# First attention of a two-layer block: keys times normalised rows, Wv once per batch

## The edit

No values are computed per token. Per batch, the keys of each half are multiplied by the normalised rows `xn` (not yet scaled and shifted) and added into the whole of bank 7, 256 channels of rows by 256 channels of keys. At the end of the batch's first phase ScalarE copies these sums out with the scale of the modulation into `kxT`, TensorE multiplies them by Wv, and VectorE masks the product and adds the part of the shift: the shift row times Wv (computed once at the start of the batch), masked, times the sum of the keys. The sums of the keys come from an accumulating output of the VectorE operation that makes `kT`, in place of two columns of ones beside the values. Left out below are the semaphore counts of the constants, the shape of the tile of values, and the declarations of names.

```diff
-        v_tok = sb("v_tok", [P, 2, GT, K, P + 2], on=l0)
+        kxT = sb("kxT", [P, K, C], on=l0)
+        shift_wide = sb("shift_wide", [P, K, P], on=l0)
+        shift_kv = sb("shift_kv", [P, K, P], on=l0)
+        k_parts, k_sum = sb("k_parts", [P, K, GB], on=l0), sb("k_sum", [P, K], on=l0)
...
-        v_ready, v_made, kt_ready, kt_made, kv_added = sem("v_ready"), sem("v_made"), sem("kt_ready"), sem("kt_made"), sem("kv_added")
+        kx_ready, kx_made, kt_ready, kt_made, kv_added = sem("kx_ready"), sem("kx_made"), sem("kt_ready"), sem("kt_made"), sem("kv_added")
...
-                        act.wait_ge(v_ready, K * g + c + 1)
-                        nc.scalar.activation(v_tok[:, u, 2 * c:2 * c + 2, :, 0:P], bank[5][:].rearrange("p (a k c) -> p a k c", a=2, k=K), ACT.Copy).then_inc(v_made, 1)
...
+                act.wait_ge(kv_added, b + 1)
+                for k in range(K):
+                    nc.scalar.activation(kxT[:, k], bank[7][:, k * C:(k + 1) * C], ACT.Copy, scale=mod_col[:, 0, 1, k, b:b + 1]).then_inc(kx_made, 1)
...
+                nc.vector.tensor_copy(shift_wide[:], mod_col[:, 0, 0, :, b:b + 1].to_broadcast([P, K, P])).then_inc(kvx_made, 1)
...
-                        nc.vector.scalar_tensor_tensor(kT[:, c], uqk[:, 1], 0.0, mqk[:, 1], ALU.max, ALU.add).then_inc(qkp_made, 1)
+                        nc.vector.scalar_tensor_tensor(kT[:, c], uqk[:, 1], 0.0, mqk[:, 1], ALU.max, ALU.add, accum_out=k_parts[:, c, i:i + 1]).then_inc(qkp_made, 1)
...
+                        if (i, c) == (0, 1):
+                            dve.wait_ge(kx_ready, 2 * b + 1)
+                            nc.vector.tensor_tensor(shift_kv[:], bank[5][:, 0:K * P].rearrange("p (k c) -> p k c", k=K),
+                                                    head_mask[:].rearrange("p (o c) -> p o c", o=1).to_broadcast([P, K, P]), ALU.mult).then_inc(kvx_made, 1)
...
-                dve.wait_ge(kv_added, b + 1)
+                mask = head_mask[:].rearrange("p (o c) -> p o c", o=1).to_broadcast([P, K, P])
+                from_bank = bank[5][:, 0:K * P].rearrange("p (k c) -> p k c", k=K)
+                nc.vector.tensor_reduce(k_sum[:], k_parts[:], AX.X, ALU.add).then_inc(kvx_made, 1)
+                dve.wait_ge(kvx_made, KV_STEPS * b + 3)
                 for c in range(K):
-                    kv = bank[7][:, c * (P + 2):(c + 1) * (P + 2)]
-                    nc.vector.tensor_tensor(kv_ext[:, c, 0:P], kv[:, 0:P], head_mask[:], ALU.mult).then_inc(kvx_made, 1)
-                    nc.vector.tensor_scalar(kv_ext[:, c, P:P + HC], head_of[:], kv[:, P:P + 1], None, ALU.mult).then_inc(kvx_made, 1)
+                    nc.vector.tensor_scalar(kv_ext[:, c, P:P + HC], head_of[:], k_sum[:, c:c + 1], None, ALU.mult).then_inc(kvx_made, 1)
+                    nc.vector.tensor_scalar(shift_kv[:, c], shift_kv[:, c], k_sum[:, c:c + 1], None, ALU.mult).then_inc(kvx_made, 1)
+                dve.wait_ge(kx_ready, 2 * (b + 1))
+                nc.vector.tensor_tensor(kv_ext[:, :, 0:P], from_bank, mask, ALU.mult).then_inc(kvx_made, 1)
+                dve.wait_ge(kvx_made, KV_STEPS * b + 8)
+                nc.vector.tensor_tensor(kv_ext[:, :, 0:P], kv_ext[:, :, 0:P], shift_kv[:], ALU.add).then_inc(kvx_made, 1)
...
-                nc.tensor.matmul(bank[7][:, 0:K * (P + 2)], zeros[0:1, :], wg[0:1].rearrange("p k c -> p (k c)")[:, 0:K * (P + 2)], start=True, stop=True, skip_group_check=True)
+                nc.tensor.matmul(bank[7][:], zeros[0:1, :], wg[0:1].rearrange("p k c -> p (k c)"), start=True, stop=True, skip_group_check=True)
...
+                def add_kx(g, c, u, end):
                     pe.wait_ge(kt_made, K * g + c + 1)
-                    pe.wait_ge(v_made, K * (g + 1))
-                    for j in range(GT):
-                        last = nc.tensor.matmul(bank[7][:, c * (P + 2):(c + 1) * (P + 2)], k_tok[:, c, j], v_tok[:, u, j, c],
-                                                start=False, stop=j == GT - 1, skip_group_check=True)
+                    for k in range(K):
+                        for j in range(GT):
+                            last = nc.tensor.matmul(bank[7][:, k * C + c * P:k * C + (c + 1) * P], xn[:, u, j, k * P:(k + 1) * P], k_tok[:, c, j],
+                                                    start=False, stop=j == GT - 1, skip_group_check=True)
                     if end:
                         last.then_inc(kv_added, 1)
...
-                        wait(pe, v_made, K * g + c)
-                        for j in (2 * c, 2 * c + 1):
-                            for k in range(K):
-                                last = nc.tensor.matmul(bank[5][:, (j % 2) * C:(j % 2 + 1) * C], hT[:, u, k, j * P:(j + 1) * P],
-                                                        wqkv[:, k, 2 * C:3 * C], start=k == 0, stop=k == K - 1)
-                        last.then_inc(v_ready, 1)
+                        if c + i == 0:
+                            pe.wait_ge(kvx_made, KV_STEPS * b + 1)
+                            for c2 in range(K):
+                                for k in range(K):
+                                    last = nc.tensor.matmul(bank[5][:, c2 * P:(c2 + 1) * P], shift_wide[:, k], wqkv[:, k, 2 * C + c2 * P:2 * C + (c2 + 1) * P],
+                                                            start=k == 0, stop=k == K - 1)
+                            last.then_inc(kx_ready, 1)
...
-                            add_kv(g - 1 + c, 1 - c, u if c else 1 - u, False)
...
                 turn_k(g, 1)
-                add_kv(g, 1, u, True)
+                add_kx(g, 1, u, True)
                 n += GB
-                pe.wait_ge(kvx_made, 2 * K * (b + 1))
+                pe.wait_ge(kvx_made, KV_STEPS * b + 2)
+                for c in range(K):
+                    for k in range(K):
+                        pe.wait_ge(kx_made, K * b + k + 1)
+                        last = nc.tensor.matmul(bank[5][:, c * P:(c + 1) * P], kxT[:, k, c * P:(c + 1) * P], wqkv[:, k, 2 * C + c * P:2 * C + (c + 1) * P],
+                                                start=k == 0, stop=k == K - 1)
+                last.then_inc(kx_ready, 1)
+                pe.wait_ge(kvx_made, KV_STEPS * (b + 1))
                 pe.wait_ge(row_step, 6 + 2 * B)
                 for s in range(SLOTS):
                     if s < TB:
```

More of the change, by code:

```diff
@@ L374, in program @@
         HOTS = 5 * G
+        KV_STEPS = 9
         SLOTS1 = HOTS + 19
@@ L594, in _ @@
             nc.gpsimd.memset(ones[:], 1.0).then_inc(const_made, 1)
-            nc.gpsimd.memset(v_tok[:, :, :, :, P:P + 2], 1.0).then_inc(const_made, 1)
             nc.gpsimd.memset(zeros[:], 0.0).then_inc(const_made, 1)
-            pool.wait_ge(const_made, 7)
+            pool.wait_ge(const_made, 6)
             nc.gpsimd.affine_select(out=ident[:], in_=ident[:], compare_op=ALU.not_equal, fill=1.0, base=0,
@@ L605, in _ @@
                                     pattern=[[-D, HC]], channel_multiplier=1).then_inc(const_made, 1)
-            pool.wait_ge(const_made, 10)
+            pool.wait_ge(const_made, 9)
             nc.gpsimd.affine_select(out=hm, in_=hm, compare_op=ALU.is_ge, fill=0.0, base=D - 1,
@@ L925, in _ @@
         def _(dve):
-            dve.wait_ge(const_made, 8)
+            dve.wait_ge(const_made, 7)
             nc.vector.tensor_reduce(ident_b[:], ident[:].rearrange("p (t e) -> p e t", e=E), AX.X, ALU.add).then_inc(r_mask, 1)
@@ L1667, in _ @@
             columns(0, 0, 2, bank[7])
-            pe.wait_ge(const_made, 12)
+            pe.wait_ge(const_made, 11)
             def turn(n, u):
@@ L1736, in turn_k @@
                     last.then_inc(kt_ready, 1)
-                def add_kv(g, c, u, end):
+                def add_kx(g, c, u, end):
                     pe.wait_ge(kt_made, K * g + c + 1)
-                    pe.wait_ge(v_made, K * (g + 1))
-                    for j in range(GT):
-                        last = nc.tensor.matmul(bank[7][:, c * (P + 2):(c + 1) * (P + 2)], k_tok[:, c, j], v_tok[:, u, j, c],
-                                                start=False, stop=j == GT - 1, skip_group_check=True)
+                    for k in range(K):
+                        for j in range(GT):
+                            last = nc.tensor.matmul(bank[7][:, k * C + c * P:k * C + (c + 1) * P], xn[:, u, j, k * P:(k + 1) * P], k_tok[:, c, j],
+                                                    start=False, stop=j == GT - 1, skip_group_check=True)
                     if end:
@@ L1792, in _ @@
                         if c or i:
-                            add_kv(g - 1 + c, 1 - c, u if c else 1 - u, False)
+                            add_kx(g - 1 + c, 1 - c, u if c else 1 - u, False)
                 turn_k(g, 1)
-                add_kv(g, 1, u, True)
+                add_kx(g, 1, u, True)
                 n += GB
-                pe.wait_ge(kvx_made, 2 * K * (b + 1))
+                pe.wait_ge(kvx_made, KV_STEPS * b + 2)
[6 more added lines that the diff above has]
```

(1 more changed line is left out.)

## The computation

```python
h = _layernorm(x, axis=-1) * (1 + ca) + sa          # scale and shift per batch and channel
qkv = (h @ Wqkv).reshape(Bb, Nn, 3, H, D).transpose(2, 0, 3, 1, 4)
q, k, v = qkv[0], qkv[1], qkv[2]
gates = sigmoid(h @ Wg + bg)                        # per head and channel
q = elu(q * gates) + 1.0
k = elu(k * gates) + 1.0
kv = einsum('bhnd,bhne->bhde', k, v)
k_sum = k.sum(axis=2)
out = einsum('bhnd,bhde->bhne', q, kv) / (einsum('bhnd,bhd->bhn', q, k_sum)[..., None] + 1e-08)
x = x + ga * (out @ Wp + bp)
```

## Baseline

| | before |
|---|---|
| time, median of 3 runs | 1398.03 us (1396.85 to 1399.25) |
| profiled execution, its own time | 1399.16 us |
| span of the trace | 1397.4 us |
| PE busy | 1280.8 us (92%) |
| PEld busy | 1066.2 us (76%) |
| DVE busy | 840.5 us (60%) |
| ACT busy | 597.3 us (43%) |
| mean granted TensorE clock | 0.953 |

### Its profile

The page is one execution under the profiler, slowest core; times in us unless marked ns, Lnnn a source line. Parts: engine busy times, 40 slices in busy tenths (PEclk is TensorE's granted clock), DMA queues, the critical chain, the costliest instruction groups (busy, mean ns, idle before and its releaser), DMA issues.

```text
span 1397.4 us, 23976 instructions
## 1 busy us (share of the span) xinstructions
PE 1280.8 (92%) x7884; PEld 1066.2 (76%) x7885; DVE 840.5 (60%) x2524; ACT 597.3 (43%) x1366; POOL 401.4 (29%) x322
## 2 busy tenths in 40 slices
PE   7989889878999999999998999999972599999996
PEld 4557545668999999999995566666662599999995
DVE  5467377885887767666555277778668333333332
ACT  3332223236777877777862332222211233322331
POOL 1000000012655655655643011111001133333332
PEclk9999899987999999999999999999995699999998
DMA  7001300024445544544654100000002866566650
GB/s 252 0 0 61 124 1 1 29 84 134 129 103 135 130 104 134 133 120 111 169 116 132 64 18 28 31 31 30 31 16 85 327 186 179 167 178 184 186 155 7
DMA packets 84211, 143.42 MB, mean 103 GB/s; under 512 B 13648, under 2 KB 69568, under 8 KB 77984
## 3 DMA queue, kind: packets, MB, share of 16 engines
q1 hardware_dynamic: 63328, 115.95, 24.0%
q0 software_dynamic: 20800, 26.44, 10.7%
HBM read 112.79 MB, written 30.49 MB: 103 GB/s over the span
## 4 chain that ended last, share of the span: by engine, by line
PE 70%; issue 23%; DVE 3%; ACT 2%; DMA 1%; POOL 1%; POOLq 0%; DVEq 0%; SPq 0%; ACTq 0%
PE bank L1932 13%; PE bank L1879 13%; PE bank L2127 10%; PE bank L2150 10%; PE bank L1988 6%; PE bank L2082 2%; PE bank L1997 2%; PE bank L2004 2%; PE bank L1992 2%; PE bank L2086 2%; PE bank L1862 1%; PE bank L1870 1%; PE bank L2048 1%; PE bank L2088 1%; PE bank L2058 1%
## 5 line engine op out<-in xcount | busy, mean ns | idle before, releaser
L586 POOL TENSOR_TENSOR rstd<-var_eps,half 128x4 f32<-128x4 f32 x48 | 57.2, 1191 | 563.2 <-DVE var_eps L1011 563.2
L649 POOL DMA_INDIRECT acc_dram<-y_out,put_tok x80 | 141.0, 1762 | 167.0 <-DVE y_out L1315 155.1
L1358 DVE TENSOR_TENSOR hid_lo<-hid,hid_hi 128x258 fp32r<-128x258 f32 (+1 forms) x256 | 109.3, 427 | 130.7 <-ACT hid L837 128.7
L919 ACT ACTIVATE o_midT<-bank,o_b 128x128 f32<-128x128 f32 x312 | 85.2, 382 | 206.2 <-DVE o_b L1610 189.4
L833 ACT ACTIVATE hid_hi<-bank,b_now 128x258 fp32r<-128x258 f32 (+1 forms) x256 | 123.3, 482 | 91.5 <-PE bank L1932 88.3
L1932 PE MATMUL bank<-pT_hi,w_hi 128*128 128x256 f32 (+1 forms) x512 | 150.9, 295 | 4.2 <-DVE pT_lo L1287 2.3
L2127 PE MATMUL bank<-oT,w_now 128*128 128x128 f32 x1248 | 147.6, 277 | 0.0
L1879 PE MATMUL bank<-hid_hi,w_hi 128*128 128x256 f32 (+1 forms) x512 | 147.6, 288 | 0.0
L1932 PE MATMUL bank<-pT_hi,w_lo 128*128 128x256 f32 (+1 forms) x512 | 146.2, 286 | 0.0
L1932 PE MATMUL bank<-pT_lo,w_hi 128*128 128x256 f32 (+1 forms) x512 | 145.8, 285 | 0.0
L1879 PE MATMUL bank<-hid_lo,w_hi 128*128 128x256 f32 (+1 forms) x512 | 144.9, 283 | 0.0
(11 more groups left out here) (288 smaller groups left out, 2528.8 us busy)
## 6 DMA issues: line engine op xcount, KB each, us to landing
w_now<-ew_in SPq DMA_DIRECT2D x39, 1024.0 KB, 6.1
w_raw<-L_ffn_w_in SPq DMA_DIRECT2D x32, 1024.0 KB, 5.2
e_w<-ew_in SPq DMA_DIRECT2D x8, 1024.0 KB, 10.7
feat_dram<-feat_n SPq DMA_DIRECT2D x8, 514.0 KB, 3.3
norm_dram<-xn SPq DMA_DIRECT2D x8, 512.0 KB, 3.0
acc_dram<-X SPq DMA_DIRECT2D x8, 512.0 KB, 4.1
y_dram<-X SPq DMA_DIRECT2D x8, 512.0 KB, 2.9
X<-L_attn_x_in SPq DMA_DIRECT2D x1, 2048.0 KB, 17.9
```

Source lines behind the costliest of these rows:

```text
L649: nc.gpsimd.indirect_dma_start(out=acc_dram, out_offset=rows_at(put_tok, q, j), in_=y_out[0:n, q % 2, j], in_offset=None, bounds_check=B * ...
L919: nc.scalar.activation(o_midT[:, u, m], bank[1 + m // 2][:, (m % 2) * P:(m % 2 + 1) * P], ACT.Relu, bias=o_b1[:, u, m:m + 1]).then_inc(o_m ...
L1358: nc.vector.tensor_tensor(hid_lo[:, m, 0:n], hid[:, m % 4, 0:n], hid_hi[:, m, 0:n].bitcast(f32), ALU.subtract).then_inc(hid_lo_made, 1)
```

## A guess before measuring

TensorE was nearly full in the first phases, but waits for other engines kept most savings off the path. Terms +4.8, -1.7, -0.9, +5.6, +0.7 gave +8.5, less a little at closing halves, +7.5: 1405.5 us, likeliest 1399 to 1411.

## On the chip

Run time went up by 0.69%.

| | before | after |
|---|---|---|
| time, median | 1398.55 us (4 runs) | 1408.72 us (1405.32 to 1410.12, 4 runs) |
| ratio after to before | | 1.0069, 95% interval 1.0056 to 1.0082 |
| profiled execution | 1399.16 us | 1410.12 us, the slowest of its four |
| span of the trace | 1397.4 us | 1408.4 us |

The change makes the kernel 0.7% slower. Repeated later on another chip it took 1408.89 us beside 1398.47 us, ratio 1.0085 (1.0068 to 1.0101). One of the 17 executions of the kernel before that stood beside it took 3278.43 us, counts as slow and is left out of that ratio.

A forecast was written before the change was run, and what follows sets the result against it.

The forecast's parts named there:

- TensorE's busy time, 13 us less: First phases: values gone, 30.4 us busy, against 17.4 us more for doubled additions into bank 7; little of it on the path.
- The values stood where TensorE would wait anyway: First phases: the value matmuls filled time in which TensorE would wait anyway, so little of the saving shortens the path.
- the rival: First phases: TensorE's work alone sets them, 13 us less, 5 to 6 us at ends, about 1390 us; chance of faster 0.14.
- The second halves, +4.8 us in six: Second halves of groups: removed 1.89 us become wait for xn, addition grows from 1.06 to about 2.1 us; +0.8 us each.
- The first halves of batch 1, -1.7 us for two: Batch 1: 1.9 us saved, 1.06 and 0.69 paid, about 0; 0.8 gained in two halves with row matmuls between.
- The opening halves: The opening half, in the first phases: a gain of about 0.9 us.
- the closing halves: Closing halves of the first phases: a little less, taking the sum from +8.5 to +7.5 us.
- First halves of batch 2, nothing gained: Batch 2: TensorE waits 1.01 us for the counts, so the chain is VectorE's and nothing is gained.
- The ends, +2.8 us each: End of each batch: last addition to queries 3.6 us instead of 1.17, addition 1.0 longer, keys 0.55 earlier; twice, +5.6.
- The wider zeroing matmul and the accumulating output, +0.7: The wider zeroing matmul and the accumulating output of the key sums together add about 0.7 us.
- Nothing behind absorbs it: Stages after the batch ends: they are TensorE's too, so the added time is not absorbed.

## Looking back

### Why the prediction was right in its direction, and where its steps missed

The main cause of the measured 10 us: the value matmuls had filled the time in which TensorE waits for the next normalised rows; without them it stands for about 2 us there, and behind that wait the granted clock often drops from 2.4 to 1.2 GHz, which costs another 1.2 to 1.6 us each time. In the trace of the changed kernel five stretches of the first phases run their addition at the lower clock, in 2.7 to 3.5 us in place of 2.0: four second halves and the closing of batch 2, 7.4 us in all.

The evidence: filling the six waits with 10 us of useless matmuls made the kernel about 4 us faster (1404.65 us; ratio to the kernel before 1.0047, against 1.0069 and 1.0085), and in the profiled executions the first query of batch 2 came 7.6 us sooner, with all five stretches at full clock. Putting the addition ahead of the turn of the rows, with the same work, gave 1402.22 us and no such stretch, though this order also hides the doubled addition behind VectorE's work, 0.5 us in a half. The second cause is the serial product with Wv at each batch's end, 2.05 us in batch 1 at full clock; without it the kernel took 1402.76 us. With the addition ahead of the turn and without the product it took 1396.0 us, 0.998 of the kernel before (0.9973 to 0.9993).

The first query of batch 2 comes 11.55 us later than before. By the lengths of the halves, with the kernel whose waits were filled as the measure without those five stretches, that is 7.4 us of lower clock, 3.2 for the second halves at full clock, 4.7 for the ends and 1.7 for the wider zeroing; less 4.0 that the first and opening halves give back, 1.2 because the kernel before has one stretch at the lower clock in the second phase of batch 1 that the changed kernel hasn't, and 0.2 at the start.

Point by point:

- The forecast: 1405.5 us, slower. Measured 1408.72 us. The time lies in the range of 1399 to 1411 us, in part by luck. The effects that the prediction named came to about 5.6 us at full clock, where it had 7.5; the clock, for which it had no term, brought some 6 more.
- TensorE's busy time, 13 us less: it was 2.5 us less. The addition grew by 20.7 us and not 17.4, and the matmuls of the product and the shift (4.6 us), the wider zeroing (1.7) and slower turns (1.4) were not in that sum. The forecast did not rest on it.
- "The values stood where TensorE would wait anyway": right. In batch 1 the turn of the rows starts 7.8 to 7.9 us behind the half's gate matmuls before and after, and the wait grew from about 0.4 to 2.1 us. Taking the value matmuls alone out of the kernel before removed 23.0 us of busy time and only 6.6 us of time. This refutes the rival, by which TensorE's sum of work sets these phases and the changed kernel takes 1390 us.
- The second halves, +4.8 us in six: this step failed in its reason. It took the removed work to become a wait and nothing more, and put the price on the addition that doubles to 2.1 us. At full clock a second half of batch 1 grew by 0.53 us, not 0.8 (the addition 0.89 longer; off that go the wait of 0.21 for the modulated rows and 0.15 by which the next records, now without a wait, start before the addition's last one has ended); with the clock down it grew by 2.15. In the profiled execution the six halves cost 9.2 us, of which 5.9 go when the waits are filled. The prediction held no term for the clock: this is the step that was missing.
- The first halves of batch 1, -1.7 us for two: three gained 0.94 each, -2.8. In the third, 16 small matmul records of modulation columns (1.84 us) lie between the turn of the keys and the addition and cover the copy of the keys as the row matmuls do. The opening halves gave 0.8 and 0.55, where 0.9 in all was put. The 1 us that the prediction took off at the closing halves had no row behind it.
- First halves of batch 2, nothing gained, because TensorE waits 1.01 us for VectorE's counts there: the number is right (8.49 us each before; 8.51, 8.68 and 8.50 after), the reason isn't. The row with the wait of 1.01 us, at 225.50 us, belongs to a second half: the turn of `xn` follows it, and only second halves have that turn. The first half in front of it has no wait for counts:

```profile
215.94 0.17 PE L1684 MATMUL bank<-count,same_e 128*128 128x3 bf16 x1
215.97 3.68 PE L1760 MATMUL bank<-hT,wqkv 128*128 128x512 f32 x8
...
225.50 0.18 PE L1684 MATMUL bank<-count,same_e 128*128 128x3 bf16 x1 [1.01 <-DVE count_out L1028]
...
232.01 1.65 PE L1675 MATMUL bank<-ident,xn 128*128 128x128 f32 x8
```

  What happened is what the prediction had for batch 1: the values went, and a wait of 0.69 us for the copy of the keys and an addition 0.99 longer took their place. That VectorE paces batch 2 all the same shows where only the values were taken out: the first halves shrank by 0.8 us, and the wait for counts in the second halves grew by as much, from 1.01 to 1.79 us.
- The ends, +2.8 us each: 2.04 us in batch 1, 4.06 in batch 2. At full clock the second is 2.62 (measured with the waits filled: 16.07 against 13.45 us); the other 1.44 are again an addition at the lower clock, 3.48 us against 2.05. The mechanism was right, its size in batch 1 too large: from the end of the last addition to the first query 2.84 us pass, not 3.6, as the first of the eight matmul records starts 0.66 us behind the addition, while the second copy is still running.
- The wider zeroing matmul and the accumulating output, +0.7: the zeroing alone took 0.84 us more in each batch; the accumulating output delayed nothing that can be seen (below).
- "Nothing behind absorbs it": right. The rest of the span took 1139.9 us against 1140.4, and 1138.7 to 1143.4 in the other kernels measured.

The trace shows both levels of the clock: sixteen equal records took 1.95 us with the granted clock at 1.00, and up to 3.48 us in stretches where it was down. Around one wait of 2.18 us it was 1.00 until TensorE was at work again, 0.50 from 55 to 57 us, and 1.00 again from 58 us, with TensorE at work without a pause since 53.42 us. The Trainium skill, "TensorE: Matmul & The Clock Gate", Part 1, "What's actually happening", says of these two levels, 1.2 and 2.4 GHz, that "the default state is throttled, and activity releases the throttle"; the trace agrees, as the clock came back while TensorE was busy. With the order swapped there was nearly as much idle time in the same stretches, a granted clock of 1.00 instead of 0.86, and second halves of 10.68 us instead of up to 12.84. The same page of the Trainium skill, under "Loop structure matters more than you think", says that the loop nest decides whether matmuls stay warm; the swapped order agrees.

Open: why the clock fell behind some waits and not behind others. In the four profiled executions with long waits for the rows (the changed kernel twice, without the product, and with only the values taken out) there are 24 such waits, of 1.55 to 2.19 us, and the clock fell behind 12 of them; with the waits filled or the addition ahead of the turn it fell behind none of 18. But a long wait is not the only place. In the closing of batch 2, behind waits of only 1.2 and 0.7 us, the clock fell in four of the six profiled executions that have this closing: in the changed kernel both times, without the product, and with the addition ahead of the turn and no product. It did not fall there with the long waits filled, nor with the addition ahead of the turn alone. In the changed kernel the records just before and just behind the long waits are transposes; no run here shows whether that matters. In batch 1 of the changed kernel there was no fall behind the first of the three waits, of 2.09 us, and one behind each of the next two, of 2.18 us; a second profiled execution had the same pattern (11.20, 12.63 and 12.83 us). It also isn't settled how much of the spread of the whole times (1405.3 to 1413.6 us) comes from this, as only profiled executions show the places.

### What to carry to other kernels

Work that TensorE does just ahead of a wait for another engine may cost nothing, and taking it out may cost time twice: the wait takes its place, and the work behind the wait may run at the lower clock. Before removing matmuls, look for what ends the next wait; if that stays where it is, move other TensorE work into the gap (here the addition ahead of the turn brought the second halves of batch 1 back to 10.68 us) or split one wait into two. The second half of this advice is only likely: waits of 0.7 and 1.2 us kept the clock up in every second half, but not in every closing. A sum that is rearranged so that a product comes once at its end puts that product, with its copies and hand-overs, on the path at a point where nothing runs beside it: 2.05 us here at the end of batch 1.

### What the hardware did that I had not expected

- In the changed kernel the granted clock dropped behind single waits of 1.7 to 2.2 us in four of six cases: 0.86 over the 12 us around them, 1.00 with the wait filled. A second profiled execution had its falls at the same places.
- About the same idle time in two waits of 0.8 and 1.1 us left it at 1.00 in all six second halves. Waits of 1.2 and 0.7 us in the closing of batch 2 did not always: the addition behind them took 2.05 us in two kernels and 3.06 to 3.48 us in three others.
- The accumulating output of a VectorE operation over 128x512 shows as one extra record of 0.08 us; the operation itself stayed at 0.69 us, and the next one started 0.62 us behind its start, as before (0.61), so it delayed nothing:

```profile
99.76 0.69 DVE L1194 SCALAR_TENSOR_TENSOR kT<-uqk,mqk 128x512 f32<-128x512 f32 x1 [0.91 <-ACT mqk L770]
100.38 0.08 DVE L1194 DVE_READ_ACCUMULATOR kT<-uqk,mqk 128x1 f32 x1
100.38 0.69 DVE L1195 SCALAR_TENSOR_TENSOR qT<-uqk,mqk 128x512 f32<-128x512 f32 x1
```
